# Limiting the indirect scatters and gathers in flight in a fused mixture-of-experts and attention kernel

## The edit

GpSimd waits, ahead of each scatter, for the landing of the scatter two back (the one with the same k of the tile before). Scatters with k = 0 and k = 1 now count on a semaphore each, so whoever waits for all scatters of a group waits for both. Ahead of a gather with k = 0 it waits for both gathers of the tile two back, so three are in flight at most; ahead of one with k = 1 for both of the tile before, so two are.

```diff
-        s_sc = sem("s_sc")
+        s_sc = [sem(f"s_sc{n}") for n in range(2)]
...
         def act_xn(e, m):
             e.wait_ge(R["rstd"], m.q + 1)
-            after(e, s_sc, 16 * 2 * GT * m.scattered)
+            all_scattered(e, m.scattered)
...
+        def all_scattered(e, groups):
+
+            for n in range(2):
+                after(e, s_sc[n], 16 * GT * groups)
...
                 if beat and k == 0:
                     beat(e, t)
-                e.indirect_dma_start(xsc[:, :], at(posu[g.p], t, k), xnS[:, g.tile(t)], None).then_inc(s_sc, 16)
+                after(e, s_sc[k], 16 * (GT * g.i + t))
+                e.indirect_dma_start(xsc[:, :], at(posu[g.p], t, k), xnS[:, g.tile(t)], None).then_inc(s_sc[k], 16)
+
+        def gathered(e, g, t):
+
+            if t >= 0:
+                e.wait_ge(s_g[t % GY], 32 * (g.i * (2 if t % GY < GT - GY else 1) + t // GY + 1))
...
                 y = (t % GY * 2 + k) * D
+                gathered(e, g, t - 2 + k)
                 e.indirect_dma_start(yg[:, y:y + D], None, ys[:, :], at(posg[g.p], g.order[t], k)).then_inc(s_g[t % GY], 16)
...
             if g is S3:
 
-                e.wait_ge(s_sc, 16 * 2 * GT * (g.i + 1))
+                all_scattered(e, g.i + 1)
...
                     first = [rows_at(e, g, k) for k in range(FIRST_X)]
-                    e.wait_ge(s_sc, 16 * 2 * GT * (g.i + 1))
+                    all_scattered(e, g.i + 1)
```

## The program it belongs to

```python
weights, sel = jax.lax.top_k(xf @ gate_w, k=2)
weights = jax.nn.softmax(weights, axis=-1)
h = swiglu(jnp.einsum('ecd,td->tec', dense_1_w, xf) + dense_1_b[None])
y = jnp.einsum('edf,tef->ted', dense_2_w, h) + dense_2_b[None]
out = jnp.einsum('tkd,tk->td', jnp.take_along_axis(y, sel[:, :, None], axis=1), weights)

x = x + 0.5 * moe0(layernorm(x));  x = x + attn0(layernorm(x))
x = x + 0.5 * moe0(layernorm(x));  x = x + 0.5 * moe1(layernorm(x))
x = x + attn1(layernorm(x));       x = x + 0.5 * moe1(layernorm(x))
```

## The kernel as it stood

| | before |
|---|---|
| median of 3 runs | 1033.59 us (1032.34 to 1034.17) |
| profiled execution, its own time | 1035.54 us |
| its span | 1033.7 us |
| TensorE matmuls busy | 953.5 us (92%) |
| VectorE busy | 778.3 us (75%) |
| GpSimd busy | 459.4 us (44%) |
| 96 scatters (line 2212), busy, mean | 96.3 us, 1003 ns |
| 96 gathers (line 2228), busy, mean | 95.9 us, 999 ns |

### One profiled run, no edit

The page is one execution under the profiler, slowest core; times in us unless marked ns, Lnnn a source line. Parts: engine busy times, 40 slices in busy tenths (PEclk is TensorE's granted clock), DMA queues, the critical chain, the costliest instruction groups (busy, mean ns, idle before and its releaser), DMA issues.

```text
span 1033.7 us, 18279 instructions
## 1 busy us (share of the span) xinstructions
PE 953.5 (92%) x5092; PEld 732.0 (71%) x5092; DVE 778.3 (75%) x3092; ACT 576.8 (56%) x1313; POOL 459.4 (44%) x538
## 2 busy tenths in 40 slices
PE   4989988999999999986999999999999999999993
PEld 2668866778787787765897677875666666668872
DVE  5765899999989999997455875446878787775233
ACT  3447654455544545533675554867776767763541
POOL 2630069987667857866001754002702050051034
PEclk9999965555555555555899999999999999999997
DMA  9976413000420000003685314741100000015852
GB/s 309 322 230 184 149 37 141 16 14 11 81 24 11 10 1 6 11 9 110 195 237 180 111 55 143 204 122 26 42 1 1 1 22 1 1 35 169 246 163 72
DMA packets 63460, 95.66 MB, mean 93 GB/s; under 512 B 12144, under 2 KB 41984, under 8 KB 63232
## 3 DMA queue, kind: packets, MB, share of 16 engines
q1 hardware_dynamic: 46272, 71.94, 23.9%
q0 software_dynamic: 6144, 12.60, 4.1%
q10 hardware_dynamic: 10944, 9.97, 2.9%
HBM read 69.94 MB, written 30.83 MB: 97 GB/s over the span
## 4 chain that ended last, share of the span: by engine, by line
PE 41%; DVE 3%; issue 2%; POOL 2%; ACT 2%; SPq 2%; DMA 1%; POOLq 0%; ACTq 0%; DVEq 0%
PE bank L806 10%; PE bank L409 6%; PE bank L791 5%; PE bank L422 4%; PE bank L366 4%; PE bank L781 3%; PE bank L378 3%; PE bank L775 3%; POOL yg L2228 1%; PE bank L397 1%; DMA xb<-xsc 1%; PE bank L323 1%; PE bank L767 1%; DMA yg<-ys,posg 1%; SPq L2360 0%
## 5 line engine op out<-in xcount | busy, mean ns | idle before, releaser
L2228 POOL DMA_INDIRECT yg<-ys,posg x96 | 95.9, 999 | 143.7 <-issue 69.5
L1827 DVE MAX8 vb<-sg 128x8 f32<-128x256 f32 x384 | 142.7, 409 | 0.0
L1857 POOL TENSOR_SCALAR vb<-sS,vb 128x256 f32<-128x256 f32 x126 | 115.7, 931 | 52.2 <-DVE vb L1827 52.2
L2212 POOL DMA_INDIRECT xsc<-xnS,posu x96 | 96.3, 1003 | 45.2 <-issue 22.3
L556 PEld LDWEIGHTS bank<-kn,qn 128*128 128x128 f32 x512 | 114.1, 326 | 1.5 <-ACT qn L1171 1.5
L409 PE MATMUL bank<-xbT,ws 128*128 128x256 f32 x456 | 112.6, 384 | 0.1
L556 PE MATMUL bank<-kn,qn 128*128 128x17 f32 x512 | 108.3, 352 | 1.0 <-ACT qn L1171 1.0
L1165 ACT ACTIVATE hb<-sS,negm 128x256 f32<-128x256 f32 x128 | 58.0, 503 | 81.9 <-POOL negm L2244 80.8
L1829 DVE MATCH_REPLACE8 sg<-vb,sg 128x256 f32<-128x256 f32 x256 | 102.2, 404 | 0.0
L1863 POOL TENSOR_TENSOR hb<-vb,hb 128x512 f32<-128x512 f32 x63 | 80.1, 1271 | 43.8 <-ACT hb L1165 33.5
L366 PE MATMUL bank<-xnT,ws 128*128 128x512 f32 x192 | 93.0, 614 | 0.8 <-ACT xnT L979 0.8
(11 more groups left out here) (225 smaller groups left out, 1918.4 us busy)
## 6 DMA issues: line engine op xcount, KB each, us to landing
ws<-tab_m SPq DMA_DIRECT2D x46, 450.0 KB, 3.9
ws<-tab_m SPq DMA_DIRECT2D x54, 321.0 KB, 3.4
xb<-xsc SPq DMA_DIRECT2D x76, 128.0 KB, 3.0
ys<-ysb ACTq DMA_DIRECT2D x76, 128.0 KB, 3.4
xsc<-qn SPq DMA_DIRECT2D x3, 2048.0 KB, 16.1
pk<-packed SPq DMA_DIRECT2D x1, 3209.0 KB, 10.8
tab_m<-packed SPq DMA_DIRECT2D x5, 512.0 KB
ws<-packed SPq DMA_DIRECT2D x8, 256.0 KB, 5.0
```

The source lines that it names most:

```text
L1827: e.max(m8s[:, m:m + 8], s).then_inc(A["tk"], 1)
L1857: i = e.tensor_scalar(msk[:, n * S:n * S + S], sS[:, s:s + S], m[:, n, TOPK - 1:TOPK], None, ALU.is_ge)
L2212: e.indirect_dma_start(xsc[:, :], at(posu[g.p], t, k), xnS[:, g.tile(t)], None).then_inc(s_sc, 16)
L2228: e.indirect_dma_start(yg[:, y:y + D], None, ys[:, :], at(posg[g.p], g.order[t], k)).then_inc(s_g[t % GY], 16)
```

## A guess before measuring

The prediction took TensorE (92% busy) to bound the kernel, with GpSimd's indirect transfers setting the end only in short places. Its terms, 2.5 + 1 + 4 + 0.5 = 8 us, gave 1041.6 us; it predicted 1041 us, range 1035 to 1054.

## Timing with the edit

The edit cost 3.7% of the run time.

| | before | after |
|---|---|---|
| median | 1032.39 us (8 runs, 1030.76 to 1034.17) | 1071.3 us (8 runs, 1066.0 to 1073.44) |
| ratio, 95% interval | | 1.0371 (1.035 to 1.0393) |
| profiled execution, its own time | 1035.54 us | 1068.59 us |
| its span | 1033.7 us | 1066.8 us |

A forecast was written before the change was run, and what follows sets the result against it.

The forecast's parts named there:

- the first group's scatters: Start of the kernel, 24 scatters beside busy DMA engines: last landing 8 us later, some 4 us reaching the chain.
- the gathers beside the second dense pass: Gathers on the chain at 575 to 580 us: 1 us, by the same rule as the gathers at the end.
- the third group's scatters: They end 6 us before their first block is read, and may let 0.5 us through.
- the last scatters: Late in the kernel: a quiet scatter lands after 2.24 us, so they lose nothing.
- the end: Gathers are the chain at the kernel's end: 0.2 to 0.5 us for each of the 8 last tiles, 2.5 us in sum.
- A wait already met: Ahead of GpSimd's scatters and gathers, which already have one or two waits: a met wait seems to cost nothing.
- The slack: Between the first block's load, started at 64.71 us and taken as 3.0 us, and TensorE's use at 71.48: 3.8 us.
- The far side of the prediction: First group's scatters: loaded landing of 5 us or more, each of 16 scatters 1.2 us later, some 15 us exposed.

## Looking back

### Why the prediction was wrong

The prediction was 1041 us, 8 us more, in a range of 1035 to 1054; it came to 1071.3. The direction was right, and so was the mechanism in the main: GpSimd stands for landings. The steps that failed are the terms of the sum. All were too small: 4 us for the first group's scatters (13.7 in the trace), 1.5 us for the gathers beside the second dense pass and the third group's scatters (10.4), nothing for the last scatters (2.0), 2.5 us for the end (5.3). Behind two of them stands an error of mechanism, that GpSimd goes on at the landing.

**The main cause.** The kernel takes 38.9 us more because each pair of indirect transfers now pays the round trip of a landing. Waits for the landing two back leave GpSimd idle until it comes, and the last landing of a group of scatters or gathers holds up all that follows. With the same waits for older landings, a scatter six back and the gathers of a tile five back, the kernel took 1033.5 us against 1033.0 (ratio 1.001, 0.9998 to 1.0022), so neither the wait instructions nor the semaphores of their own cost anything that the runs can tell; unmet waits do. With four scatters and four or five gathers in flight it took 3.8 us more, with two scatters and two or three gathers 38.9. With only the scatters waiting it took 26.9 us more, with only the gathers 7.6.

**A wait already met costs nothing: held,** by the run with the waits six scatters back.

**The first group's last landing comes 8 us later, and 4 of them reach the chain: too small, and the largest miss.** The last of the 24 scatters started 18.9 us later (80.56 against 61.64) and TensorE began its first block 13.7 us later (85.2 against 71.5). With the waits on these 24 scatters alone the kernel took 15.4 us more. I had stretched the 2.24 us of one quiet scatter by a half, as an estimate; the first pairs beside the zero fills were 7.0 and 6.8 us apart, and in the run with only the scatters waiting the transfers took 2.2 to 6.2 us to land. Of the 18.9 us the quiet round trip explains about 5.5 (24 x 1.49, half of a pair's 2.98, against 24 x 1.26). The other 13 go with the load: twelve scatters took 32 us at a DMA share of 0.80, and twelve 19 us at 0.12. Within the first stretch the share fell to 0.24 for a while, and the pair of scatters there took 3.5 us, between pairs of 6.8 and 5.4 us. A kernel with the fills removed wasn't run, so this rests on the trace. The slack was 5 us, against the 3.8 that I had taken. The far side of the prediction, a loaded landing of 5 us or more with some 15 us exposed, is what this term came to; it stood there as the far side and not in the sum. The page "DMA: Bandwidth & Descriptors" of the Trainium skill says, under "SWDGE vs HWDGE vs iDMA", that a DMA engine goes round-robin between the queues of both kinds of descriptors, GpSimd's, written by software, and those of the other engines, made by hardware. The trace agrees insofar as the scatters, with a queue of their own, overtook a fill: the scatter of 30.69 us had landed when the next went out at 37.65, and a fill of 2 MB that was issued between 22.4 and 28.9 us took 20.0 us, so it landed after 42.

TensorE's 15 us of standing cost a little beyond themselves. Between 72 and 86 us it was granted 0.57 of full speed, near the 1.2 GHz level, and 0.75 in the next 10 us; the stretches by engine, of the kernel after (PE, PEld, DVE, ACT, POOL busy, granted clock, DMA share, GB/s):

```profile
72.00:86.00 14.00, 0.69 (x2) 0.29 (x2) 0.00 (x0) 0.03 (x1) 6.29 (x7) 0.57 0.20 61
86.00:96.00 10.00, 9.51 (x42) 8.20 (x43) 3.28 (x14) 6.40 (x17) 0.34 (x2) 0.75 0.82 240
```

The first eight matmuls of a block took 3.62 us there and 1.89 before. After that the sparse attention's first matmul came 16.0 us later (160.2 against 144.2), 2.3 more than the first block; those 2 us were gone again at the first block of the second sorted group.

**A quiet scatter lands after 2.24 us, so the last scatters, with two starts 2.5 us apart, lose nothing: wrong.** I took the landing that the trace shows for the moment at which GpSimd goes on. Quiet pairs of scatters stand 2.98 us apart: 2.23 to the landing, then 0.72 until the next start. The chain of waits of the kernel after shows the parts, for a scatter that GpSimd waits for, for a gather, and for a scatter that SyncE waits for:

```profile
937.86 2.23 DMA xsc<-xnS,posu
...
940.12 0.02 POOLq L75
940.13 0.72 issue
...
590.63 2.59 DMA yg<-ys,posg
...
593.25 0.04 POOLq L2223
593.29 0.18 issue
...
662.17 2.53 DMA xsc<-xnS,posu
664.70 0.02 SPq L75
```

The rows of lines 75 and 2223 are the waits. Each is passed 0.03 us after the landing, by SyncE at once; what follows until GpSimd starts the next transfer is 0.72 us ahead of a scatter and 0.18 us ahead of a gather. The same page of the Trainium skill says, under "Anatomy of one DMA — SWDGE (gpsimd) path", that a semaphore is only updated when the target memory has confirmed the last byte, and that HBM is the slowest to do so. That isn't what the 0.72 us are: the wait was over before they began, and the scatters, which write to memory, landed sooner (2.23 us) than the gathers, which write to the core's own buffer (2.59). What GpSimd does in them stays open. The price is sure: a scatter takes 0.23 us more even without load, 1.49 against 1.26.

**The gathers beside the second dense pass cost 1 us and the third group's scatters 0.5 us: too small, 10.4 us.** This is the second largest part. The 24 gathers of the second sorted group took 36.1 us from first to last start (31.8 before), the 24 scatters of the third 44.3 us (38.2 before), and two of the latter stood 2.80 and 2.44 us, the second of them after a landing of 3.90 us. In the timeline of GpSimd after:

```profile
651.52 0.97 POOL L2218 DMA_INDIRECT xsc<-xnS,posu  x1 [2.80 <-DMA xsc<-xnS,posu]
652.80 0.96 POOL L2218 DMA_INDIRECT xsc<-xnS,posu  x1 [0.30 <-issue]
656.20 0.96 POOL L2218 DMA_INDIRECT xsc<-xnS,posu  x1 [2.44 <-DMA xsc<-xnS,posu]
```

I had costed the two side by side, but they are one row on one engine: late gathers start the scatters later, and the scatters delay the block loads. Counted from the second group's first block, the third group's first scatter started 6.7 us later than before, and the 24 took 6.1 us more; 2.4 us of it was slack. When only the gathers waited, the stretch between the first blocks of the two groups grew by 0.8 us, since GpSimd had stood 6.55 us in it for VectorE's positions anyway; when only the scatters did, by 4.5 us; with both, by 10.4. The wait in the timeline of GpSimd before:

```profile
616.52 0.96 POOL L2212 DMA_INDIRECT xsc<-xnS,posu  x1 [6.55 <-DVE posu L1565]
```

That slack can be used once, and this would explain why the two runs' 26.9 and 7.6 us make 34.5 and not 38.9 us. It isn't shown: with every wait but those of the first group's scatters, so with both in this stretch, it grew by only 6.3 us.

**The last scatters lose nothing: wrong, 2.0 us** from the start of the second attention to the end of the last dense pass's first layer. The scatters of the last group stood 10.2 us for landings there, most of them 0.77 us at a time, the quiet round trip above; one stood 2.32.

**The end costs 2.5 us, 8 tiles at 0.2 to 0.5: right for one tile, wrong in the count.** The gathers' pairs stood 2.93 us apart on average (1036.02 to 1056.56 in seven steps), 0.43 more than before; the last three show it:

```profile
1050.95 0.94 POOL L2240 DMA_INDIRECT yg<-ys,posg  x1 [1.26 <-DMA yg<-ys,posg]
1052.20 0.94 POOL L2240 DMA_INDIRECT yg<-ys,posg  x1 [0.31 <-issue]
1053.69 0.94 POOL L2240 DMA_INDIRECT yg<-ys,posg  x1 [0.55 <-DMA yg<-ys,posg]
```

The landing was 2.4 to 3.2 us, so my 2.57 to 2.78 and 0.15 to 0.3 were near. But all 12 tiles of the last group count, as its gathers already ran back to back from the first (24 in 28.9 us). I took the place where the chain of waits moves from TensorE to GpSimd, 8 tiles before the end, for the place where GpSimd becomes the limit. The cost was 5.3 us.

What stays open: 33.1 us are placed in the trace of one execution, and the medians are 38.9 apart. The 5.9 us between come from which executions were profiled: the one before took 1035.54 us, 3.2 above its kernel's median, the one after 1068.59, 2.7 below its. Why they differ from their medians wasn't shown. The runs after spread over 7.4 us, those before over 3.4; that each wait is now as long as its landing happens to be would fit. The 1.5 us from the third group's first block to the second attention have no explanation either.

### What to carry to other kernels

A limit on transfers in flight is free when (transfers allowed) x (time to issue one) is about the slowest round trip in the stretch or above it. Here 6 x 1.26 = 7.6 us for the scatters cost nothing that the runs can tell, with the slowest landing after 7.0 us; 4 x 1.26 = 5.0 us cost 3.8 us, and 2 x 1.26 = 2.5 us 38.9 us. The gathers of these runs were allowed nine or ten, four or five, and two or three in flight. Take the round trip up to the moment at which the waiting engine starts again, in the busiest stretch, and not from the landing of a quiet transfer. When several groups of late work share one engine before the same reader, add their delays first and subtract the slack once.

### What the runs showed of the hardware

- An indirect scatter of 128 rows to memory let GpSimd go on 2.98 us after its start: the landing came after 2.23 us, and 0.72 us passed between the wait for it and the next scatter. After the landing of an indirect gather into the core's buffer this was 0.18 us.
- Beside busy DMA engines the same scatter took up to 6.2 us to land, against a median of 2.3 us over the kernel (the run in which only the scatters wait).
- Waits that are already met didn't move the 0.30 us between two indirect transfers.
